# The gate's eight columns carried through the output projection, the residual row added on VectorE, the bias on GpSimd

### What does this kernel compute?

```python
h = concat([cls, patches(x) @ W.T + b]) + pos          # 64 images x 37 tokens, 256 features
n = layernorm(h)
q, k, v = heads(n @ Wq.T + bq), heads(n @ Wk.T + bk), heads(n @ Wv.T + bv)
# feature_map(t): t /= 4;  exp(t @ R - 0.5 * sum(t * t))
q_, k_ = feature_map(q), feature_map(k)
kv = einsum('bhnd,bhne->bhde', k_, v)
z = 1 / (q_.sum(-1) + 1e-8)
h = h + einsum('bhnd,bhde,bhn->bhne', q_, kv, z) @ Wo.T + bo
y = layernorm(h)
xn = y * rsqrt(mean(y * y) + 1e-6) * rms_w
scores = softmax(xn @ gate_w.T)                        # 8 experts, top 1
e = argmax(scores)
h = h + (silu(xn @ W1[e] + b1[e]) @ W2[e] + b2[e]) * max(scores)
```

### What was edited?

The gate is linear in the new residual row apart from mean and deviation, so its eight products can be summed ahead of the normalization. Stage 1 multiplies the normalized rows by the gate's weights in blocks of four tiles (gate_cols) and scales them back into h_tok's eight new columns (gate_rows); Wo and the bias get the same eight columns. GpSimd adds the bias row to five tiles of h_tok in each of the first four groups (add_bo). In the output projection TensorE does the six matmuls with 264 columns alone, VectorE adds the bank to the row of h_tok and takes its statistics, ScalarE keeps them, and g_tok, gT, their transposes and the gate's matmuls are gone. Square root and reciprocal are done once for all tiles, ahead of three new steps that make the logits.

```diff
+        gap = Region(5 * EB, 6 * EB)
+        g_hi = gap.put("g_hi", [P, KD, P], F32R)
+        g_lo = gap.put("g_lo", [P, KD, P], F32R)
+        xg = gap.put("xg", [P, NT * P], F32)
+        woT = gap.put("woT", [P, KD, D], F32)
...
+            def add_bo(tiles):
+                for i in tiles:
+                    nc.gpsimd.tensor_tensor(h_tok[:, i, :], h_tok[:, i, :], bo_bc[:], ALU.add).then_inc(S.h_bo, 1)
...
+                if isinstance(g, int) and g < 4:
+                    if g == 0:
+                        pool.wait_ge(S.hg_done, 1)
+                    add_bo(range(5 * g, min(5 * g + 5, NT)))
+            pipeline(pool, NG, 1, split_sums, 4)
...
-                    nc.scalar.activation(std[:, p % 2:p % 2 + 1], mvt[p % 2][:, 1:2], ACT.Sqrt,
-                                         bias=eps_ln[:, 0:1]).then_inc(S.std_ready, 1)
+                    nc.scalar.activation(std[:, bass.ds(j, 1)], mvt[p % 2][:, 1:2], ACT.Sqrt, bias=eps_ln[:, 0:1])
+                    nc.scalar.copy(mean1[:, bass.ds(j, 1)], mvt[p % 2][:, 0:1]).then_inc(S.std_ready, 1)
...
+                if p % 4 == 0 and (not isinstance(i, int) or i >= 8):
+                    xg_out(i - 8, 4 * P)
+
+            def xg_out(first, cols):
+                act.wait_ge(S.xg_mm, (first + 4) // 4)
+                nc.scalar.copy(xg[0:NE, bass.ds(first * P, cols)], bk(6)[0:NE, 0:cols]).then_inc(S.xg_out, 1)
+            pipeline(act, NT, 3, body, 8, 4)
+            xg_out(16, (NT - 16) * P)
+            act.wait_ge(S.woT_mm, 1)
+            nc.scalar.copy(woT[:].rearrange("p k d -> p (k d)"), bk(7)).then_inc(S.woT_ready, 1)
...
-                    act.wait_ge(S.h2_bn, j + 1)
-                    nc.scalar.copy(h_tok[:, bass.ds(j, 1), :].rearrange("p a d -> p (a d)"),
-                                   bk(WO_BANK[(p + 2) % 4])[:, 0:D]).then_inc(S.h2_kept, 1)
                     act.wait_ge(S.h2_mv, j + 1)
-                    nc.scalar.activation(std[:, q:q + 1], mvt[q][:, 1:2], ACT.Sqrt, bias=eps_n[:, 0:1],
-                                         scale=1.0 + RMS_EPS).then_inc(S.h2_std, 1)
-                j = i - 3
-                if inside(j, NT):
-                    act.wait_ge(S.gT_mm, j + 1)
-                    nc.scalar.copy(gT[1 - q][:].rearrange("p k t -> p (k t)"), bk(3 - q)[:, 0:D]).then_inc(S.gT_ready, 1)
+                    nc.scalar.copy(mr[:, bass.ds(j, 1), :].rearrange("p a s -> p (a s)"), mvt[q][:]).then_inc(S.mr_kept, 1)
...
+                if isinstance(g, int) and g == 0:
+                    act.wait_ge(S.gprep_mm, 1)
+                    nc.scalar.copy(wo_hi[:, :, D:], bk(7)[:, 0:KD * NE].rearrange("p (k e) -> p k e", k=KD)).then_inc(S.wog_hi, 1)
...
-            pipeline(act, NT, 3, residual, 4, 4, start=3)
-            act.wait_ge(S.rt, 3)
+            pipeline(act, NT, 2, residual, 4, 4, start=3)
+            act.wait_ge(S.mr_kept, NT)
+            nc.scalar.activation(std2[:], mr[:, :, 1], ACT.Sqrt, bias=eps_n[:, 0:1], scale=1.0 + RMS_EPS).then_inc(S.h2_std, 1)
+            act.wait_ge(S.rt, RT_EXP)
...
+            def gate_prep():
+                dve.wait_ge(S.cst_in, CST)
+                V.memset(g_hi[:].bitcast(F32), 0.0)
+                V.memset(g_lo[:].bitcast(F32), 0.0)
+                V.tensor_tensor(gate_rms[:, :, 0, :], gate_sb, rms_c[:, :, None].broadcast_to([P, KD, NE]), ALU.mult).then_inc(S.g_done, 1)
+                dve.wait_ge(S.g_done, 1)
+                V.tensor_copy(g_hi[:, :, 0:NE], gate_rms[:, :, 0, :])
+                V.tensor_tensor(gate_rms[:, :, 1, :], gate_rms[:, :, 0, :], bo_c[:, :, None].broadcast_to([P, KD, NE]),
+                                ALU.mult).then_inc(S.g_done, 1)
+                dve.wait_ge(S.g_done, 2)
+                V.tensor_tensor(g_lo[:, :, 0:NE], gate_rms[:, :, 0, :], g_hi[:, :, 0:NE].bitcast(F32), ALU.subtract).then_inc(S.g_split, 1)
...
-            V.memset(bo_split[:].bitcast(F32), 0.0).then_inc(S.bo_hi, 1)
-            dve.wait_ge(S.bo_hi, 1)
-            V.tensor_copy(bo_split[0:1, :], bo_raw[0:1, :])
-            V.tensor_copy(bo_tmp[64:65, :], bo_raw[64:65, :]).then_inc(S.bo_hi, 1)
-            dve.wait_ge(S.bo_hi, 2)
-            V.tensor_tensor(bo_split[64:65, :], bo_raw[64:65, :], bo_tmp[64:65, :].bitcast(F32),
-                            ALU.subtract).then_inc(S.bo_ready, 1)
...
+            def gate_rows():
+                dve.wait_ge(S.gprep_mm, 1)
+                dve.wait_ge(S.std_ready, NT)
+                h_gate = h_tok[:, :, D:]
+                V.tensor_tensor(h_gate, bk(6)[:, 0:NT * NE].rearrange("p (i e) -> p i e", e=NE),
+                                std[:, :, None].broadcast_to([P, NT, NE]), ALU.mult)
+                V.tensor_copy(bo_bc[:, D:], bk(6)[:, GSUM + NE:GSUM + 2 * NE])
+                V.tensor_copy(g_sum[:], bk(6)[:, GSUM:GSUM + NE]).then_inc(S.gprep_read, 1)
+                dve.wait_ge(S.gprep_read, 1)
+                V.tensor_tensor(hg_mean[:], mean1[:, :, None].broadcast_to([P, NT, NE]),
+                                g_sum[:, None, :].broadcast_to([P, NT, NE]), ALU.mult).then_inc(S.gprep_read, 1)
+                dve.wait_ge(S.wog_hi, 1)
+                V.tensor_tensor(wo_lo[:, :, D:], bk(7)[:, 0:KD * NE].rearrange("p (k e) -> p k e", k=KD),
+                                wo_hi[:, :, D:].bitcast(F32), ALU.subtract)
+                dve.wait_ge(S.gprep_read, 2)
+                V.tensor_tensor(h_gate, h_gate, hg_mean[:], ALU.add).then_inc(S.hg_done, 1)
...
             def stats(i, p):
                 q = p % 2
-                j = i - 1
-                if inside(j, NT):
-                    dve.wait_ge(S.wo_mm, j + 1)
-                    V.bn_stats(bn[1 - q][:], bk(WO_BANK[(p + 3) % 4])[:, 0:D]).then_inc(S.h2_bn, 1)
-                    settle(dve, S.h2_bn, j + 1, S.cst_in, CST)
-                    V.bn_aggr(mvt[1 - q][:], bn[1 - q][:]).then_inc(S.h2_mv, 1)
-                j = i - 2
-                if inside(j, NT):
-                    dve.wait_ge(S.h2_std, j + 1)
-                    V.reciprocal(mvt[q][:, 1:2], std[:, q:q + 1]).then_inc(S.h2_rstd, 1)
-                    dve.wait_ge(S.h2_kept, j + 1)
-                    dve.wait_ge(S.h2_rstd, j + 1)
-                    V.tensor_copy(mr[:, bass.ds(j, 1), :].rearrange("p a s -> p (a s)"), mvt[q][:])
-                    after(dve, S.gT_mm, j - 1)
-                    V.tensor_scalar(g_tok[q][:], h_tok[:, bass.ds(j, 1), :].rearrange("p a d -> p (a d)"),
-                                    mvt[q][:, 0:1], mvt[q][:, 1:2],
-                                    ALU.subtract, ALU.mult).then_inc(S.g_ready, 1)
-            pipeline(dve, NT, 2, stats, 4, 4)
+                after(dve, S.mr_kept, i - 1)
+                dve.wait_ge(S.wo_mm, i + 1)
+                h = h_tok[:, bass.ds(i, 1), :].rearrange("p a d -> p (a d)")
+                V.tensor_tensor(h, h, bk(WO_BANK[p])[:, 0:DE], ALU.add).then_inc(S.h2_kept, 1)
+                settle(dve, S.h2_kept, i + 1, S.h_bo, NT)
+                V.bn_stats(bn[q][:], h_tok[:, bass.ds(i, 1), 0:D].rearrange("p a d -> p (a d)")).then_inc(S.h2_bn, 1)
+                settle(dve, S.h2_bn, i + 1, S.cst_in, CST)
+                V.bn_aggr(mvt[q][:], bn[q][:]).then_inc(S.h2_mv, 1)
+            dve.wait_ge(S.h_bo, NT)
+            pipeline(dve, NT, 0, stats, 4, 4)
...
-            dve.wait_ge(S.logits_mm, NT)
-            logit = bk(4)[:, 0:R]
-            logit_ei = logit.rearrange("p (i e) -> p e i", e=NE)
-            r("max", V.tensor_reduce(mx[:], logit.rearrange("p (i e) -> p i e", e=NE), AX.X, ALU.max))
+            dve.wait_ge(S.mr_kept, NT)
+            r("shift_mean", V.tensor_tensor(logit[:], mr[:, :, 0][:, :, None].broadcast_to([P, NT, NE]),
+                                            g_sum[:, None, :].broadcast_to([P, NT, NE]), ALU.mult))
+            need("shift_mean")
+            r("centred", V.tensor_tensor(logit[:], h_tok[:, :, D:], logit[:], ALU.subtract))
+            dve.wait_ge(S.h2_std, 1)
+            V.reciprocal(mr[:, :, 1], std2[:]).then_inc(S.h2_rstd, 1)
+            need("centred")
+            dve.wait_ge(S.h2_rstd, 1)
+            r("logit", V.tensor_tensor(logit[:], logit[:], mr[:, :, 1][:, :, None].broadcast_to([P, NT, NE]), ALU.mult))
+            need("logit")
+            logit_ei = logit[:].rearrange("p i e -> p e i")
+            r("max", V.tensor_reduce(mx[:], logit[:], AX.X, ALU.max))
...
+            def gate_cols(first, cols):
+                for k in range(KD):
+                    ins = mm3(bk(6)[:, 0:cols], (g_hi[:, k, :], g_lo[:, k, :]),
+                              (xn_hi[:, k, bass.ds(first * P, cols)], xn_lo[:, k, bass.ds(first * P, cols)]), k == 0, k == KD - 1)
+                ins.then_inc(S.xg_mm, 1)
+
+            def wo_T():
+                for k in range(KD):
+                    for m in range(KD):
+                        ins = nc.tensor.transpose(bk(7)[:, m * D + k * P:m * D + (k + 1) * P],
```

(166 more changed lines are left out.)

2 lines of the change are left out of this document (removed).

### What did one profiled run look like?

The page is one execution under the profiler, slowest core; times in us unless marked ns, Lnnn a source line. Parts: engine busy times, 40 slices in busy tenths (PEclk is TensorE's granted clock), DMA queues, the critical chain, the costliest instruction groups (busy, mean ns, idle before and its releaser), DMA issues.

```text
span 467.4 us, 10322 instructions
## 1 busy us (share of the span) xinstructions
PE 418.8 (90%) x3255; PEld 400.7 (86%) x3256; DVE 308.5 (66%) x560; ACT 244.0 (52%) x443; POOL 232.9 (50%) x328
## 2 busy tenths in 40 slices
PE   3899987999999999979994368999999999999991
PEld 3899987999999999978993367999999999999981
DVE  3577894674574566545667628777887877878860
ACT  3555655454354345334553047666766766766640
POOL 3677735533452353303340425566666667667642
PEclk9999998999999999987997559999999999999998
DMA  8655309000000000019946910111110110111100
GB/s 292 226 159 163 112 5 356 2 0 1 2 0 0 0 0 0 0 27 382 367 125 98 376 46 11 45 37 34 43 34 30 36 45 30 34 42 30 23 2 0
DMA packets 22297, 37.56 MB, mean 80 GB/s; under 512 B 4958, under 2 KB 15732, under 8 KB 22021
## 3 DMA queue, kind: packets, MB, share of 16 engines
q1 hardware_dynamic: 19780, 31.44, 21.0%
q0 software_dynamic: 2496, 5.87, 4.5%
HBM read 32.36 MB, written 5.92 MB: 82 GB/s over the span
## 4 chain that ended last, share of the span: by engine, by line
PE 79%; DVE 10%; DMA 3%; issue 3%; POOL 2%; ACT 1%; SPq 1%; DVEq 1%; POOLq 0%; ACTq 0%
PE bank L910 72%; PE bank L999 3%; DMA tab_add<-tok_b 1%; PE bank L1118 1%; DVE g_tok L744 1%; PE bank L1031 1%; PE bank L959 1%; DMA out<-o_sb,si 1%; POOL payload L410 1%; DVE wq_lo L657 1%; DVE bn L733 1%; DMA row<-rows_scratch,gi 1%; DVE xhat L645 1%; DVE x_sb L899 1%; POOL act_lo L447 0%
## 5 line engine op out<-in xcount | busy, mean ns | idle before, releaser
L910 PE MATMUL bank<-xT,w_s 128*128 128x128 f32 x832 | 99.3, 279 | 0.0
L910 PEld LDWEIGHTS bank<-xT,w_s 128*128 128x128 f32 x832 | 97.6, 196 | 0.0
L447 POOL TENSOR_TENSOR act_lo<-act_f,act_hi 128x640 fp32r<-128x640 f32 x26 | 40.3, 1550 | 50.2 <-ACT act_hi L590 35.9
L874 DVE TENSOR_TENSOR act_f<-bank,b_c 128x1024 f32<-128x1024 f32 x26 | 31.8, 1224 | 26.9 <-PE bank L910 26.9
L373 POOL TENSOR_TENSOR x_lo<-x_raw,x_hi 128x384 fp32r<-128x384 f32 x38 | 39.2, 1052 | 19.6 <-ACT x_hi L469 17.6
L910 PE MATMUL bank<-wemb_hi,x_lo 128*128 128x256 f32 x114 | 35.8, 314 | 7.3 <-POOL x_lo L373 7.2
L910 PE MATMUL bank<-w_hi,act_lo 128*128 128x256 f32 x130 | 41.6, 320 | 0.0
L910 PE MATMUL bank<-wff,act_f 128*128 x156 | 38.2, 381 | 1.2 <-DVE o_sb L889 0.7
L587 ACT ACTIVATE act_f<-act_f 128x1024 f32<-128x1024 f32 x26 | 27.6, 1062 | 21.6 <-DVE act_f L874 21.6
L878 DVE TENSOR_TENSOR w_lo<-wff,w_hi 128x1280 fp32r<-128x1280 f32 x26 | 38.5, 1481 | 0.0
L582 ACT COPY w_s<-wff 128x1024 f32 x26 | 27.1, 1041 | 19.8 <-DMA wff<-W 19.8
(11 more groups left out here) (205 smaller groups left out, 1192.9 us busy)
## 6 DMA issues: line engine op xcount, KB each, us to landing
wff<-W SPq DMA_DIRECT2D x16, 1024.0 KB, 12.0
x_raw<-xin SPq DMA_DIRECT2D x19, 448.0 KB, 3.6
rows_scratch<-h_tok SPq DMA_DIRECT2D x4, 512.0 KB, 7.8
w_raw<-w_all SPq DMA_DIRECT2D x1, 1024.0 KB, 9.0
b_bc<-b SPq DMA_DIRECT2D x1, 1024.0 KB, 10.3
w_raw<-w_all SPq DMA_DIRECT2D x2, 384.0 KB, 4.3
row<-rows_scratch,gi POOLq DMA_INDIRECT x26, 2.8
out<-o_sb,si POOLq DMA_INDIRECT x26, 2.5
```

Source lines behind the costliest of these rows:

```text
L447: nc.gpsimd.tensor_tensor(act_lo[p][:], act_f[p][:, KF - KS:, :], act_hi[p][:].bitcast(F32), ALU.subtract).then_inc(S.act_lo_ready, 1)
L874: V.tensor_tensor(act_f[p][:], bank[p][:].rearrange("p a (b t) -> p (a b) t", t=P), b1_c[:, bass.ds(e, 1), :].rearrange("p a k -> p (a k)" ...
L910: return nc.tensor.matmul(o, lhsT, rhs, start=first, stop=last, skip_group_check=True)
```

### How long did it take before?

| | |
|---|---|
| time, median of 3 runs | 471.48 us (469.45 to 473.86) |
| profiled execution, its own time | 469.22 us |
| span in the profile | 467.4 us |
| busy: PE / DVE / ACT / POOL | 418.8 / 308.5 / 244.0 / 232.9 us |
| chain that ended last | PE 79%, DVE 10%, DMA 3% |

### What was expected?

The prediction took the 43 us output projection, a loop through several engines, and the stages before it as deciding. Costs of 10.4 us earlier minus 17 us saved made about 6.5 us less: 465 us, range 457 to 473.

### What happened to the run time?

Run time went up by 0.97%.

The kernel got slower. Its median is 475.73 us (474.24 to 477.87, 20 runs) against 471.06 us for the kernel before (468.52 to 474.61, 20 runs): ratio 1.0097, interval 1.0076 to 1.0118. The profiled execution took 476.49 us, its span is 474.7 us.

The account below looks back on a forecast made before the run.

Parts of the forecast that it names:

- 17 saved in the output projection: From last outT to the routing's first reduction, 43 us before: the shorter loop, less its end steps, saves 17 us.
- 10.4 paid earlier: Embedding and attention: gate blocks 5.7 us, group 0 about 4.2 us, bias adds in later groups 0.5 us.
- The gate blocks in the embedding: Embedding: four blocks of six 512-column matmuls on TensorE's full path, about 1.4 us each, 5.7 us in all.
- Group 0: First attention group: five GpSimd bias adds and the gate preparation come ahead of qs_lo, about 4.2 us.
- The bias adds of the later groups: Later attention groups: qs_lo ends some 3 us before TensorE wants it, so the adds almost hide, 0.5 us.
- sentence on the slower side: About 477 us if TensorE's clock falls in the projection and early groups each stall 4 us; slower given 0.13.
- The projection: Output projection loop through ScalarE, GpSimd, TensorE and VectorE: 1.2 us a tile, 23 us for nineteen tiles.
- The end with the square root: End of the projection: square root, its table load, reciprocal and three more logit steps add about 2.5 us.
- The last weights: Routing and expert stage keep their lengths if the last weights, asked for earlier, still arrive in time; no cost counted.

### Why was the prediction wrong?

The prediction was 465 us, faster by 6.5 us: 17 saved in the output projection, 10.4 paid earlier. Measured was 475.73 us against 471.06, slower by 1% and outside the range of 457 to 473.

**The main cause.** With the work that it moves ahead of the projection, and a low clock twice on the way, the change delays the last attention output (VectorE's last outT) by 17.2 us (207.1 to 224.3), more than the 14.0 us by which the projection becomes shorter (43.2 to 29.2). Behind it the last expert weights come late and cost another 5.2 us. The expert stage itself is 1.1 us shorter: 7.3 us in all between the two profiled executions.

**What failed in the sum.** The forecast had 10.4 us paid earlier, 17 saved, and nothing for the weights. The largest error of a single term is the weights, put at nothing on a condition: 5.2 us. Next come the saving, 3 us too large, and what was paid earlier, 6.8 us too small: 2.5 in group 0, 2.0 by a low clock behind it, 2.5 by a low clock in attention's last pass.

**What runs took out.** With GpSimd's bias adds moved behind qs_lo (the low part of the sums that TensorE reads, also GpSimd's work), and all work kept, the kernel took 470.37 us, ratio 0.9959 to the kernel before instead of 1.0097. Between the profiled executions, 5.0 us apart, 3.5 us are the adds themselves, and 1.7 us a shorter wait for the weights; another 1.7 us arose in the first 21 us of the kernel, ahead of what was moved, and stayed unexplained, and attention's last pass lost 1.8.

**The gate blocks in the embedding: right.** Four blocks of six matmuls were priced at 1.4 us each, 5.7 us in all. A tile with a block takes 3.71 us, one without 2.29; stage 1 ends 5.3 us later.

**Group 0: too small.** The adds and the gate preparation were priced at 4.2 us; the way from the end of stage 1 to the first qs_lo grew by 6.7. The adds take 3.5, inside the 3.3 to 3.9 of the forecast. The rest is the preparation, 3.2 us where less than 1 was left for it: ScalarE waits for the last, smaller gate block until 75.4 us, then copies the gate's products and the transposed Wo (xg and woT, 0.47 and 0.57 us) and reaches q_hi, the high part of q, only at 76.3 us, and GpSimd can't split its first sum before the preparation is over (79.8 us, when s_q had been done since 77.9), because the sums lie in the room of the gate's tiles. This part was read from the trace and not tried.

**The clock in attention: left out.** In group 0, where TensorE waits 1.55 us from 80.6 and 4.3 us from 86.0, the granted clock is at half, 1.2 GHz, from about 81 to 95 us (before, from about 74 to 77). From the first qs_lo to the first attention output it then takes 18.7 us instead of 16.7. With the adds moved and 2 MB of weights left out, the clock was back at full by 84 us in the profiled execution and that way took 16.8: so the 2.0 us go with the clock. The bias adds of the later groups, forecast at 0.5 us, cost 0.7.

In the last pass the clock falls again, just as the 32 output matmuls begin (217.5 us); they take 6.72 us instead of 3.66. The prediction had a fall only in its sentence on the slower side, and put it in the projection. With twelve spare matmuls in the gap before them they took 3.66 us again and the kernel 470.69 us (ratio 0.9999). With only the residual and bias matmuls of two tiles put back they took 4.00, and the kernel 474.18. Matmuls that the prediction counted as saved had kept the clock up in a stretch that it didn't price. The Trainium skill (TensorE: Matmul & The Clock Gate, "HAM oscillation — how this bites in real kernels") describes bursts of matmuls that run at the low clock because the waits between them let it fall; these traces agree in kind: behind a stretch with waits of up to 2.2 us the 32 matmuls take 6.72 us against 3.66.

**The projection: right in kind, 3 us too large.** The loop was forecast at 1.2 us a tile, round through all engines. VectorE's three instructions alone need 1.29 us (from the h_tok add at 236.35 to the next at 237.64), and the way from the last outT to the last bn_aggr is 26.6 us for nineteen tiles, 1.4 a tile. The end with the square root took 2.6 us, forecast 2.5.

**The last weights: a condition that failed.** The routing was to keep its length "if the last weights, now also asked for earlier, still arrive in time". They don't: the first expert matmul comes 28.5 us behind the first reduction, before 23.4. With 2 MB of the last 4 MB left out, the distance was 23.6 us and the kernel took 471.38 us (ratio 1.0014). With the adds moved as well it took 465.96 us (0.9898): these two costs stand in series. The trace before showed the risk: there the weights had less than 2 us to spare. Why they come late was read from the trace and not tried: the projection is 14 us shorter, but the 8 MB of weights and the row stores that are asked for in it still need their time. The DMA moved 290 to 359 GB/s from 246 to 256 us, against 68 from 240 to 248 us before. SyncE's issue of b2 then takes 6.26 us instead of 1.27, and the last weights are issued behind it.

**What was luck.** The measured 475.73 us lies close to the 477 of the prediction's sentence on the slower side, but not by its way: the bias adds and the preparation stalled the first group and hardly the later ones, and the clock fell in attention; in the projection it was back at full from about 231 us.

**What stays open.** Adds moved and TensorE filled, with all work kept, gave 469.02 us (0.9946), less than the two gains added. In the profiled execution the expert stage began 9.8 us earlier and then lost 2.5 us with a clock that fell again; how often that happens isn't known. Every stage time here is from one execution of each kernel, and the clock fell at different places in them. Why stage 1 ends 1.3 to 1.8 us earlier in the profiles with the adds moved isn't known either.

### What carries over to other kernels?

When work moves from a late stage to an earlier one that has an engine with idle time, look for the place within that engine's own order: 3.5 us of bias adds cost almost nothing behind the operation that TensorE waits for, where GpSimd then waits 4 to 7 us itself, and are paid in full ahead of it. Matmuls that are taken out may have been what held the clock, so price the matmuls that follow them at both clocks. And when a stage gets shorter, add up the bytes that must arrive during it: a transfer that was hidden behind the old length becomes the next limit. Read from the trace before how much it has to spare: here it was less than 2 us.

### What did the runs show of the hardware?

- Extra matmuls made the program faster: twelve more of 296 columns, put where TensorE waits 2.2 us for VectorE in attention's last pass, kept the granted clock at full for the 32 that followed (3.66 us against 6.72), and the ratio went from 1.0097 to 0.9999.
- SyncE's issue of one transfer, the 1 MB of b2 (the experts' second bias), took 1.27 us in the kernel before, and 6.26 us in the kernel after, where earlier transfers were still under way. The small store of mr (mean and deviation of each row) ahead of it, 19 KB in pieces of 8 bytes, took 9.7 us to land (7.3 before); from 258 to 260 us, inside that time, the DMA engines were busy 0.81 of the time and moved 9 GB/s. The Trainium skill (DMA: Bandwidth & Descriptors, "Specifications") names 512 B as the least transfer for the full rate; the trace agrees that such pieces are slow, and no run here took mr out.
